# Cross-attention with cosine scores and a routed feed-forward layer: a rebuilt beginning, row transposes by DMA in the output stage, and a stacked rank product

## The chip, the cores and the metric

One core of a Trainium2 chip runs the whole program. The metric is the device time of one execution in microseconds (us), given as the median of three runs.

## What is computed

The reference, cut to what matters (layer norms, biases and the reshapes are left out):

```python
def xattn(q, k, v):                       # k and v are the same context
    f_q, f_k, f_v = proj(q), proj(k), proj(v)          # layer norm, then w_in, 8 heads of 128
    dots = einsum('hqnd,hqmd->hqnm', f_q, f_k)
    cosine_sim = dots / (norm(f_q)[..., :, None] * norm(f_k)[..., None, :])
    q_ratio = 2.0 * minimum(q_var, 1.0) / (q_var + 1.0)    # k_ratio alike
    var_component = einsum('hqn,hqm->hqnm', q_ratio, k_ratio)
    decorr_scale = exp(-5.0 * norm(off_diagonal(feat_corr(f_q))) / (D * D))
    weights = softmax(small_net(mean(f_q), mean(f_k)))     # cw, vw, ww of each head
    mixed = cw * cosine_sim + vw * cosine_sim * decorr_scale + ww * var_component
    return einsum('hqnm,hqmd->hqnd', mixed, f_v) @ w_out.T + b_out
x = x + xattn(layernorm(x), ctx, ctx)     # x: 32 x 100 x 512, ctx: 32 x 722 x 512
x = x + layernorm(x) @ W[idx] + b[idx]    # idx from logits and a Gumbel draw
```

There is no softmax over the keys, so per batch and head a matrix of keys times values (128x128) stands for the scores, and the part with the variances is of rank one.

## The kernel before

Every engine has its program written out by hand; what orders the work is each engine's own list and the waits on semaphores. Rows go in tiles of 128 (25 tiles of x, QT; 182 tiles of the context, NKT). A product of single precision is made of three half-precision matmuls (`split_product`, L221 to L223: high times high, high times low, low times high), and a tile's 512 columns of input come to TensorE transposed.

The stages, in order of time:

- **Beginning (about 0 to 54 us).** SP loads the weights `w_in` in four pairs of heads with two tiles of x between them (L456 to L467), then the output weights, then the routed layer's rows (L473 to L478), whose index is computed first on DVE and ACT. POOL multiplies each head's weights by the layer norm's gain (L648), ACT takes the last column off (L1195 to L1199), DVE folds the bias (L1517) and takes each head's largest entry (L1536, L1541). POOL makes one maximum of 128 partitions (`partition_all_reduce`, L650), DVE makes a power of two of it (L166 to L169), TensorE transposes the weights (L866), and ACT and DVE write them as high and low halves (L1164, L1493). Then the first tile of x is projected.
- **Query tiles (to about 250 us).** For tile i: DVE moments and ACT normalise (L1325, L1026), ACT high half (L1032), POOL low half (L543) and a running sum of rows (L538), two DMA transposes on SP's queue (L485, L487), 24 matmuls in two halves, statistics of the heads on DVE (L235), hats on DVE (L1362), their transposes on TensorE (L747) and the correlations (L759, L760). x has two row slots. In step 0 POOL subtracts the routed layer's last row (L621), in step 3 POOL makes the routed layer's maximum with a second `partition_all_reduce` (L668).
- **Key tiles (to about 1480 us).** The same projection, then the products of keys and values (L807, L809), gathered per batch in PSUM, copied out by ACT (L1122), made symmetric and applied to the hats (L834). A tile that holds the end of one batch and the beginning of the next has a second piece (`straddles`, 20 of them), whose rows ACT masks (L1113).
- **Seam (to about 1520 us).** The small net, the scales of the output weights, the rank product (L949).
- **Output tiles (25, to the end).** Per tile 24 matmuls of the heads, three for the rank part (a second group of three in one tile), DVE residual and moments (L1459 to L1471), ACT normalise (L1143), four transposes of the normalised rows on TensorE (L213), high and low halves out of PSUM (L1149, L1475), twelve matmuls of the routed layer, DVE finish (L1481), store (L1153).

The order of TensorE in an output tile, which the change touches:

```python
for h in range(H):
    split_product(OO[k], P, uh[:, k, h, :], ul[:, k, h, :], wo(wh, h), wo(wl, h), h == 0, False)
    if h == HH and has(i - 1):
        out_turn(i - 1, 1 - k)          # four transposes
for g in groups:                        # rank part
    last = split_product(OO[k], P, zh[:, k, g, :], zl[:, k, g, :], rh[:, g, :], rl[:, g, :], False, g == groups[-1])
if has(i - 1):
    out_routed(i - 1, 1 - k)            # twelve matmuls
```

Of the kernel before, what the change touches and what calls it, by code (L numbers as in the profile page):

```python
# [29 lines left out]
XS = 16.0  # L30
QR_SCALE = 64.0
# [4 lines left out]
def build(nc, x, ctx_1024, ln_g, ln_b, w_in, wp_w1, wp_b1, wp_ln_g, wp_ln_b, wp_w2, wp_b2,  # L36
# [37 lines left out]
    MID = SPLIT // P  # L74
    assert QT * P == NR and NG == 2 and NR - G1 == QG and QT % 2 == 1 and MID % 2 == 0 and NKT % CB == 2 and len(begins) == 2

# [4 lines left out]
    with ExitStack() as ctx:  # L81
# [3 lines left out]
        def sem(name):  # L85
# [24 lines left out]
        cf = sb("cf", [P, 28])  # L110
# [17 lines left out]
         OMAX, OP, OS, UMAX, UP, US, O_INV, TMP, EPS_1, WMAXP, WCOL, FMAXP, OMAXP, HALF) = range(28)  # L128
# [35 lines left out]
        def power_of_two(eng, link, m, p, inv, scale):  # L164

            link(eng.tensor_scalar(m, m, 1e-30, None, ALU.max))  # L166
# [7 lines left out]
        w_g = qu[:, :, 2 * DIM:3 * DIM]  # L174
        g_bc, b_bc, junk = (qu[:, n, DIM:2 * DIM] for n in range(3))
        last_col, bias_col = qu[:, 3, DIM:DIM + H], qu[:, 3, DIM + H:DIM + 2 * H]
        w_top = qu[:, 3, DIM + 2 * H:DIM + 3 * H]
# [9 lines left out]
        WP2 = H // 2  # L187
# [3 lines left out]
        (dve_step, w_bias, w_gain, w_neg, w_sub, w_max, w_all, w_power, w_alpha, wt_pe, wt_hi, wt_lo, ot_pe, ot_act, small_pe, small_act,  # L191
         f_sub, f_max, f_all, f_power, f_scaled, f_sc, f_hi, f_lo, o_max, o_top, o_all) = (sem(n) for n in (
             "dve_step w_bias w_gain w_neg w_sub w_max w_all w_power w_alpha wt_pe wt_hi wt_lo ot_pe ot_act small_pe small_act "
             "f_sub f_max f_all f_power f_scaled f_sc f_hi f_lo o_max o_top o_all").split())

        W_BANKS = (*banks[1:8], banks[4])
# [74 lines left out]

        def has(i):
            return 0 <= i < QT

        def either(query, key, i, k):
# [3 lines left out]
            else:  # L279
# [18 lines left out]
        xin = cv.f32(2 * DIM).rearrange("p (r d) -> p r d", r=2)  # L298
        at_cin = cv.at
        cin = cv.f32(CB * DIM).rearrange("p (t d) -> p t d", t=CB)  # L300
# [5 lines left out]
        q_ld = [sem("q_ld0"), sem("q_ld1")]  # L306
        q_th = [sem("q_th0"), sem("q_th1")]
        (q_bn, q_mv, q_std, q_rinv, q_aff, q_xhat, q_acc, q_hi, q_lo, q_proj, q_stats, q_sq, q_ss, q_nrm, q_rc, q_hat,
         q_qch, q_qcl, q_qcq, q_tr, q_trc, q_fc, q_part, q_parts, q_rden, q_r) = (sem("q_" + n) for n in (
             "bn mv std rinv aff xhat acc hi lo proj stats sq ss nrm rc hat "  # L310
# [26 lines left out]
        (k_bn, k_mv, k_std, k_rinv, k_aff, k_xhat, k_hi, k_lo, k_proj, k_stats, k_sq, k_ss, k_nrm, k_nmax, k_rt, k_rc,  # L337
         k_khi, k_klo, k_part, k_parts, k_rden, k_rstep, k_r, k_m, k_mev, k_sum, k_u, k_uev) = (sem("k_" + n) for n in (
             "bn mv std rinv aff xhat hi lo proj stats sq ss nrm nmax rt rc "
# [33 lines left out]
        def one(b):  # L373
# [17 lines left out]
        batch_of = cv.f32((QT + 1) * BH).rearrange("p (i b) -> p i b", b=BH)  # L391
# [32 lines left out]
        yTl = cv.f16(DIM).rearrange("p (c n) -> p c n", c=CH)  # L424
        cv.at = at_free
# [4 lines left out]
        zf = cv.f32(NG * P).rearrange("p (g b k) -> p g b k", g=NG, k=H)  # L430
        zh = cv.f16(2 * NG * P).rearrange("p (s g n) -> p s g n", s=2, g=NG)
        zl = cv.f16(2 * NG * P).rearrange("p (s g n) -> p s g n", s=2, g=NG)
        ld_bo = sem("ld_bo")
        b_ld, b_st = [sem("b_ld0"), sem("b_ld1")], [sem("b_st0"), sem("b_st1")]
        (b_uh, b_ul, b_o, b_resb, b_x1, b_bn, b_mv, b_std, b_rinv, b_aff, b_xhat, b_xT, b_hi, b_lo, b_f, b_x2) = (
            sem("b_" + n) for n in "uh ul o resb x1 bn mv std rinv aff xhat xT hi lo f x2".split())
        OO, B_XT, FF, ZT = banks[4:6], banks[6], (banks[3], banks[7]), banks[2]
        z_f, z_t, z_h, z_l = (sem("z_" + n) for n in "f t h l".split())

        def groups_of(i):  # L440

            return (0,) * (i <= MID) + (1,) * (i >= MID)
# [8 lines left out]
        with nc.Block() as block:  # L451
            @block.sync
            def _(sp):
# [1334 lines left out]
```

## Time and profile before

| what | us |
|---|---|
| median of 3 runs | 1744.28 (1743.51 to 1744.36) |
| the profiled execution | 1745.49 |
| its span, first to last instruction | 1743.8 |
| TensorE busy | 1669.9 (96%) |
| VectorE (DVE) busy | 1362.6 (78%) |
| GpSimd (POOL) busy | 1235.0 (71%) |
| ScalarE (ACT) busy | 1100.3 (63%) |

The profile gives for each engine when its instructions began, how long one took, and what ended the idle time ahead of them. PE is TensorE, PEld its loads of the stationary operand, SPq and ACTq the queues that issue DMAs. The end of a matmul is modelled, so consecutive matmuls overlap in it: the time of one is the distance of two starts. The granted clock (PEclk) is a share of 2.4 GHz; 0.5 is the other level, 1.2 GHz.

### The profile page before, as it was taken

The page shows a single profiled execution, that of the slowest core. Times are in us where ns is not written, and L with a number is a line of the kernel's source. Part 1 is how long each engine was busy: PE and PEld are TensorE (multiplying, and loading weights), DVE is VectorE, ACT ScalarE, POOL GpSimd, SP SyncE. Part 2 cuts the span into 40 slices and gives each one's busy share as a digit, 9 for nine tenths or more (in the row PEclk, how much of TensorE's full clock was granted, in tenths as well). Part 3 has the DMA queues.
Part 4 walks back from the last instruction along what each step waited for, and adds up shares of the span by engine and source line. Part 5 has one row for each costly group of instructions (what it writes and reads, how often), then busy time and mean ns, then how long its engine had stood idle before and what let it go on. Part 6 is the DMA issues. An engine that isn't in the chain of part 4 may idle for free.

```text
span 1743.8 us, 37870 instructions
## 1 busy us (share of the span) xinstructions
PE 1669.9 (96%) x10900; PEld 951.8 (55%) x10900; DVE 1362.6 (78%) x5368; ACT 1100.3 (63%) x3204; POOL 1235.0 (71%) x3141
## 2 busy tenths in 40 slices
PE   2889999999999999999999999999999999999998
PEld 1445555555555555555555555555555565444444
DVE  6567778788888888888888888888888888666665
ACT  4566666676767776767677676767776766433332
POOL 4455548988888888888888888888888888212111
PEclk9989999999999999999999999999999999999999
DMA  6223333433333333333333333333333332011111
GB/s 169 64 55 76 74 73 71 76 83 77 82 77 78 79 80 79 81 79 80 80 79 80 77 82 77 83 75 84 74 80 80 79 76 58 19 55 55 61 61 43
DMA packets 264627, 130.29 MB, mean 75 GB/s; under 512 B 228874, under 2 KB 229029, under 8 KB 264420
## 3 DMA queue, kind: packets, MB, share of 16 engines
q1 hardware_dynamic: 260672, 121.06, 30.2%
q10 hardware_dynamic: 3748, 6.82, 1.0%
q8 instruction: 88, 1.44, 0.3%
q14 instruction: 119, 0.97, 0.2%
HBM read 67.12 MB, written 6.55 MB: 42 GB/s over the span
## 4 chain that ended last, share of the span: by engine, by line
PE 79%; ACT 6%; DVE 6%; issue 4%; POOL 4%; DMA 0%; ACTq 0%; POOLq 0%; DVEq 0%
PE bank L221 21%; PE bank L222 20%; PE bank L223 20%; PE bank L807 5%; PE bank L809 4%; PE bank L834 3%; ACT scratch L1107 2%; DVE hb L235 2%; PE bank L823 1%; PE bank L747 1%; ACT scratch L1122 1%; ACT scratch L1113 1%; DVE scratch L1420 1%; PE bank L213 1%; PE bank L949 1%
## 5 line engine op out<-in xcount | busy, mean ns | idle before, releaser
L221 PE MATMUL bank<-wh,scratch 128*128 128x512 f16 (+2 forms) x1856 | 706.5, 381 | 14.4 <-DMA scratch<-scratch 11.6
L222 PE MATMUL bank<-wl,scratch 128*128 128x512 f16 (+2 forms) x1856 | 706.4, 381 | 0.0
L223 PE MATMUL bank<-wh,scratch 128*128 128x512 f16 (+2 forms) x1856 | 706.0, 380 | 0.0
L1107 ACT ACTIVATE scratch<-bank,rc 128x128 f16<-128x128 f32 (+2 forms) x1456 | 395.1, 382 | 49.4 <-DVE rc L1412 49.4
L1420 DVE SCALAR_TENSOR_TENSOR scratch<-bank,rc,scratch 128x128 f16<-128x128 f32 (+2 forms) x1456 | 390.6, 341 | 40.7 <-ACT scratch L1107 40.3
L235 DVE BATCH_NORM_STATS2 hb<-bank 128x6 f32<-128x128 f32 (+1 forms) x1656 | 352.0, 277 | 51.1 <-PE bank L223 47.3
L591 POOL TENSOR_TENSOR scratch<-scratch,cf 128x512 f16<-128x512 f16 (+1 forms) x364 | 374.8, 1047 | 16.8 <-ACT scratch L1107 15.4
L223 PEld LDWEIGHTS bank<-wh,scratch 128*128 128x128 f16 (+2 forms) x1856 | 185.3, 100 | 217.8 <-issue 3.3
L221 PEld LDWEIGHTS bank<-wh,scratch 128*128 128x128 f16 (+2 forms) x1856 | 186.6, 101 | 187.2 <-DMA scratch<-scratch 15.3
L222 PEld LDWEIGHTS bank<-wl,scratch 128*128 128x128 f16 (+2 forms) x1856 | 185.3, 100 | 169.6 <-issue 3.5
L561 POOL TENSOR_TENSOR scratch<-xh,scratch 128x512 f16<-128x512 f32 (+1 forms) x182 | 210.5, 1157 | 15.3 <-ACT scratch L1081 15.3
L807 PE MATMUL bank<-scratch 128*128 128x132 f16 (+3 forms) x1616 | 207.6, 220 | 11.3 <-ACT scratch L1122 9.5
L809 PE MATMUL bank<-scratch 128*128 128x130 f16 (+3 forms) x1616 | 207.2, 220 | 0.0
L807 PEld LDWEIGHTS bank<-scratch 128*128 128x128 f16 (+3 forms) x1616 | 157.1, 97 | 45.7 <-issue 26.3
L809 PEld LDWEIGHTS bank<-scratch 128*128 128x128 f16 (+3 forms) x1616 | 156.8, 97 | 20.6 <-issue 0.9
L1072 ACT ACTIVATE xh<-scratch,aff 128x511 f32<-128x511 f32 (+1 forms) x182 | 156.9, 862 | 0.5 <-DVE aff L1391 0.5
L1086 ACT ACTIVATE hb<-hb 128x16 f32<-128x16 f32 (+1 forms) x182 | 40.5, 222 | 180.6 <-DVE hb L235 180.6
L614 POOL TENSOR_TENSOR scratch<-scratch,qr 128x128 f32<-128x128 f32 x26 | 11.2, 432 | 172.5 <-PE bank L855 172.4
L1378 DVE BATCH_NORM_STATS2 bst<-scratch 128x6 f32<-128x512 f32 (+1 forms) x182 | 120.8, 664 | 13.3 <-DMA scratch<-in_ctx_dram 13.2
L1081 ACT ACTIVATE scratch<-xh 128x512 f16<-128x512 f32 (+1 forms) x182 | 114.7, 630 | 5.9
L1128 ACT ACTIVATE qu<-bank 128x400 f32<-128x400 f32 x64 | 32.2, 503 | 113.5 <-PE bank L834 113.5
L1407 DVE TENSOR_REDUCE ss<-hb 128x8 f32<-128x32 f32 (+1 forms) x182 | 33.7, 185 | 75.6 <-ACT hb L1086 75.6
(256 smaller groups left out, 2347.6 us busy)
## 6 DMA issues: line engine op xcount, KB each, us to landing
scratch<-in_ctx_dram SPq DMA_DIRECT2D x170, 256.0 KB
scratch<-in_x_dram SPq DMA_DIRECT2D x50, 256.0 KB, 2.5
scratch<-scratch SPq DMA_TRANSPOSE x414, 2.4
out_dram<-scratch ACTq DMA_DIRECT2D x25, 256.0 KB, 2.0
scratch<-in_ctx_dram SPq DMA_DIRECT2D x10, 236.0 KB
qu<-in_L_xattn_w_in_dram SPq DMA_DIRECT2D x4, 512.0 KB, 7.8
qu<-in_L_xattn_w_out_dram SPq DMA_DIRECT2D x1, 2048.0 KB, 10.8
qu<-in_L_ffn_W_dram SPq DMA_DIRECT2D x1, 768.0 KB
```

The lines of the kernel that those rows point to most:

```text
L221: nc.tensor.matmul(bank[0:n, :], hi, w_hi, start=start, stop=False, skip_group_check=True)
L222: nc.tensor.matmul(bank[0:n, :], hi, w_lo, start=False, stop=False, skip_group_check=True)
L223: return nc.tensor.matmul(bank[0:n, :], lo, w_hi, start=False, stop=stop, skip_group_check=True)
L235: last = nc.vector.bn_stats(hb[0:n, par, half * HH + k, :], bank[0:n, k * D:k * D + D])
L561: nc.gpsimd.tensor_tensor(xhl[0:n, k, :], xh[0:n, k, :], xhh[0:n, k, :], ALU.subtract).then_inc(k_lo, 1)
L591: nc.gpsimd.tensor_tensor(kq[0:n, k, hs, :], kh[0:n, k, hs, 2:RC], col(HALF, n).unsqueeze(2).to_broadcast([n, HH, D]), ALU.mult).then_inc( ...
L807: nc.tensor.matmul(bank[:, at + 2:at + MC], kq[0:hi, k, h, :], moving[:, 2:MC], start=(first and h % MB == 0), stop=False, skip_group_chec ...
L809: last = nc.tensor.matmul(bank[:, at:at + RC], kl[0:hi, k, h, :], moving[:, 0:RC], start=False, stop=end, skip_group_check=True)
L1072: nc.scalar.activation(xh[0:n, k, 0:DIM - 1], cin[0:n, T % CB, 0:DIM - 1], ACT.Identity, bias=aff[0:n, k, 1:2], scale=aff[0:n, k, 0:1]).th ...
L1107: last = nc.scalar.activation(kh[0:n, k, h, 2:RC], bank[0:n, n_h * D:n_h * D + D], ACT.Copy, scale=rc[0:n, k, h:h + 1])
L1378: nc.vector.bn_stats(bst[0:n, k, :], cin[0:n, T % CB, :]).then_inc(k_bn, 1)
L1420: last = nc.vector.scalar_tensor_tensor(out=kl[0:n, k, h, :], in0=bank[0:n, n_h * D:n_h * D + D], scalar=rc[0:n, k, h:h + 1], in1=kh[0:n, ...
```

## The change

- **Weight scale from a bound.** The scale of `w_in` comes from the largest raw weight times the largest gain (and the largest bias), so it needs the loads alone and not the products with the gain. The bias column is written into the weights by DVE, scaled by 1/64 (XB), and x's column of ones becomes 64 times larger for it.
- **Maxima over partitions on TensorE.** A transpose of the column of 128 maxima, a maximum on DVE, and a matmul with ones that spreads the result (`turn_tops`, `spread_top`) stand for the first two `partition_all_reduce`. The two at the seam stay.
- **Four row slots.** x has four row slots (XR), all loaded in the beginning, slot 0 after the first pair of heads; a slot is loaded again when its row is normalised. The transposes of tile i are issued in SP's step i.
- **Later work.** The routed layer's loads move from the beginning into SP's step 2 (behind the transposes of tile 2 and the load of tile 6); what is done on them goes into steps 3 to 16, a quarter at a time. The transposes of the output weights, and the copies that ACT makes of them, go one head a step into the query steps 2 to 9 and 3 to 10.
- **Keys.** TensorE does a tile's first projection ahead of the straddling tile's second piece.
- **Output tiles.** The normalised rows are split into high and low on ACT and DVE in SBUF and transposed by two DMAs on SP's queue (the last tile as before on TensorE); the routed layer's eight matmuls of the high half come before the four of the low half. The rank part works on groups of 4 batches instead of 16: high, low and high rows of 32 (batch, head) pairs are stacked on 96 partitions, against stacked rows of the rank product, so that one matmul stands for three. A tile has one group, seven tiles have two, tile 0 has the three matmuls on 32 partitions. 24 small DMAs stack the rank product's rows.

The diff, cut to its core:

```diff
             @block.sync
                 for n in range(WP2):
                     sp.dma_start(w_raw[:, 2 * n:2 * n + 2, :], w_heads[:, 2 * n:2 * n + 2, :]).then_inc(ld_w[n], 16)
-                    if n in (1, 2):
-                        sp.dma_start(xin[:, n - 1, :], xf[rows(n - 1), :]).then_inc(q_ld[n - 1], 16)
+                    for i in ((0,), (), (), (1, 2, 3))[n]:
+                        sp.dma_start(xin[:, i, :], xf[rows(i), :]).then_inc(q_ld[i], 16)
...
-                sp.wait_ge(route_idx, 1)
-                idx = sp.value_load(r_idx[0:1, 0:1], min_val=0, max_val=n_ops - 1)
-                sp.dma_start(f_raw[:, 0:CH - 1, :], f_rows[:, 0:CH - 1, :]).then_inc(ld_f, 16)
-                sp.dma_start(f_raw[0:P - 1, CH - 1, :], f_rows[0:P - 1, CH - 1, :]).then_inc(ld_f, 16)
-                sp.dma_start(f_raw[P - 1:P, CH - 1, :], ffn_b[bass.ds(idx, 1), :]).then_inc(ld_f, 16)
-                sp.dma_start(f_last, f_last_row.partition_broadcast(P)).then_inc(ld_f, 16)
-                sp.wait_ge(ld_zero, 1)
-                sp.dma_start(f_last3[0:P - 1, :], f_last_row.partition_broadcast(P - 1)).then_inc(ld_f, 16)
...
+                def load_routed():
+                    sp.wait_ge(route_idx, 1)
...
                 def query_step(i, k):
-                    if i >= 2:
-                        sp.wait_ge(q_xhat, i - 1)
-                        sp.dma_start(xin[:, k, :], xf[rows(i), :]).then_inc(q_ld[k], 16)
-                        query_turn(i - 2, k)
+                    if has(i + 2):
+                        query_turn(i, k)
+                    if has(i + XR):
+                        sp.wait_ge(q_xhat, i + 1)
+                        sp.dma_start(xin[:, i % XR, :], xf[rows(i + XR), :]).then_inc(q_ld[i % XR], 16)
+                    if i == 2:
+                        load_routed()
...
+                def routed_turn(i):
+                    wait(sp, b_f, i)
+                    sp.wait_ge(b_hi, i + 1)
+                    sp.dma_start_transpose(out=yTh, in_=yh).then_inc(b_thh, 16)
+                    sp.wait_ge(b_lo, i + 1)
+                    sp.dma_start_transpose(out=yTl, in_=yl).then_inc(b_thl, 16)
+                def stack_rank_rows(g):
+                    half, q = g // PER, g % PER
+                    src = slice(q * FR, q * FR + FR)
+                    sp.wait_ge(x_rl, half + 1)
+                    for part, rows_of in ((0, rh), (1, rh), (2, rl)):
+                        sp.dma_start(rs[part * FR:part * FR + FR, g, :], rows_of[src, half, :]).then_inc(ld_rs[stack_of(g)], 16)
                 def out_step(i, k, groups):
+                    if i == 1:
+                        sp.wait_ge(x_rb, NG)
+                        stack_rank_rows(0)
+                    if i == 2:
+                        for g in range(1, PER):
+                            stack_rank_rows(g)
+                    if 3 <= i < 3 + NF - PER:
+                        stack_rank_rows(PER + i - 3)
                     wait(sp, b_resb, i - 1)
                     sp.dma_start(res[:, k, :], xf[rows(i), :]).then_inc(b_ld[k], 16)
+                    if has(i - 1):
+                        routed_turn(i - 1)
...
             @block.gpsimd
                 for h in range(H):
                     pool.wait_ge(ld_w[h // 2], 16)
                     pool.tensor_tensor(w_g[:, h, :], w_raw[:, h, :], g_bc, ALU.mult).then_inc(w_gain, 1)
-                pool.wait_ge(w_max, 1)
-                pool.partition_all_reduce(col(WMAX), col(WMAXP), P, RMAX).then_inc(w_all, 1)
+                    if h == H - 3:
+                        query_low(0, 0)
+                query_low(1, 1)
...
-                    if i == 3:
-                        pool.wait_ge(f_max, 1)
-                        pool.partition_all_reduce(col(FMAX), col(FMAXP), P, RMAX).then_inc(f_all, 1)
...
             @block.tensor
+                def turn_tops(ready, tops, done):
+                    pe.wait_ge(ready, 1)
+                    nc.tensor.transpose(TOPS, tops, ident[:, :]).then_inc(done, 1)
+                def spread_top(ready, top, done):
+                    pe.wait_ge(ready, 1)
+                    nc.tensor.matmul(TOP, ones[0:1, :], top, start=True, stop=True, skip_group_check=True).then_inc(done, 1)
...
+                turn_tops(w_max, col(WMAXP), w_tops)
+                turn_weights(0, range(CH - 1))
+                spread_top(w_bound, cf[0:1, WTOP:WTOP + 1], w_all)
+                turn_weights(0, (CH - 1,))
+                turn_weights(1, range(CH - 1))
                 query_proj(0, 0, 0)
+                pe.wait_ge(w_power, 1)
+                turn_weights(1, (CH - 1,))
                 query_proj(0, 0, 1)
...
                 def key_step(T):
+                    key_proj(T, 0)
                     if T - 3 in straddles:
                         key_outer(T - 3, 1)
-                    key_proj(T, 0)
...
                         split_product(OO[k], P, uh[:, k, h, :], ul[:, k, h, :], wo(wh, h), wo(wl, h), h == 0, False)
-                        if h == HH and has(i - 1):
-                            out_turn(i - 1, 1 - k)
...
-                    for g in groups:
-                        last = split_product(OO[k], P, zh[:, k, g, :], zl[:, k, g, :], rh[:, g, :], rl[:, g, :], False, g == groups[-1])
+                    for s, (g, t) in enumerate(groups):
+                        pe.wait_ge(ld_rs[stack_of(g)], 16 * 3 * (1, PER - 1, PER)[stack_of(g)])
+                        last = nc.tensor.matmul(OO[k][:, :], zs[0:3 * FR, k, s, :], rs[0:3 * FR, g, :], start=False, stop=(s == len(groups) - 1),
+                                                skip_group_check=True)
...
             @block.vector
                     if has(i - 2):
                         out_finish(i - 2, k)
                     out_residual(i, k)
                     out_moments(i, k)
+                    if i < QT - 1:
+                        out_low(i, k)
```

How the change moves instructions shows best on SP's queue after the loads of the beginning. In these rows `qu` holds the routed layer's rows and `scratch` the rows and transposes of x; before:

```order
L467 DMA qu<-in_L_xattn_w_out_dram 128x4x1024
...
L473 DMA qu<-in_L_ffn_W_dram 128x3x512
...
L474 DMA qu<-in_L_ffn_W_dram 127x512
...
L475 DMA qu<-in_L_ffn_b_dram 1x512
...
L476 DMA qu<-in_L_ffn_W_dram 128x512
L478 DMA qu<-in_L_ffn_W_dram 127x512
L492 DMA scratch<-in_x_dram 128x512
L485 DMA_TRANSPOSE scratch<-scratch 128x4x128
L487 DMA_TRANSPOSE scratch<-scratch 128x4x128
```

and now, from the transposes of tile 2 on:

```order
L501 DMA_TRANSPOSE scratch<-scratch 128x4x128 [waits q_hi,q_proj]
L503 DMA_TRANSPOSE scratch<-scratch 128x4x128 [waits q_lo]
L522 DMA scratch<-in_x_dram 128x512 [waits q_xhat]
L507 TENSOR_LOAD qu [waits route_idx]
...
L510 DMA qu<-in_L_ffn_W_dram 128x3x512
...
L511 DMA qu<-in_L_ffn_W_dram 127x512
...
L513 DMA qu<-in_L_ffn_W_dram 128x512
L515 DMA qu<-in_L_ffn_W_dram 127x512 [waits ld_zero]
L501 DMA_TRANSPOSE scratch<-scratch 128x4x128 [waits q_hi,q_proj]
```

The routed layer's five loads stood ahead of the first transposes, and stand now between those of tile 2 and those of tile 3.

On TensorE in an output tile (`fh` and `fl` are the routed layer's weights, `scratch<-` the rank part, `ident` the transposes), before:

```order
L855 MATMUL bank<-ident,scratch 128x128
...
L213 MATMUL bank<-ident,xh 128x128 x4
...
L221 MATMUL bank<-scratch 128x512
L222 MATMUL bank<-scratch 128x512
L223 MATMUL bank<-scratch 128x512
L221 MATMUL bank<-fh,scratch 128x512
L222 MATMUL bank<-fl,scratch 128x512
L223 MATMUL bank<-fh,scratch 128x512
```

and now:

```order
L920 MATMUL bank<-ident,scratch 96x128 [waits z_l,z_f]
...
L1085 MATMUL bank<-scratch 128x512 [waits ld_rs2,z_l]
L905 MATMUL bank<-fh,scratch 128x512 [waits b_thh,b_x2]
L906 MATMUL bank<-fl,scratch 128x512
...
L912 MATMUL bank<-fh,scratch 128x512 [waits b_thl]
```

The four transposes and two of the three matmuls of the rank part are gone, and the routed matmuls wait for DMAs (b_thh, b_thl).

## Rows read from the trace of the kernel before

**Rows 1.** The page, busy time and share of the span of each engine

```profile
PE 1669.9 (96%) x10900; PEld 951.8 (55%) x10900; DVE 1362.6 (78%) x5368; ACT 1100.3 (63%) x3204; POOL 1235.0 (71%) x3141
```

**Rows 2.** Windows: length, then busy us of PE, PEld, DVE, ACT, POOL, PEclk, DMA share, GB/s

```profile
45.00:112.00 67.00, 53.56 (x317) 30.34 (x318) 37.07 (x134) 39.06 (x85) 34.15 (x68) 0.94 0.24 56
345.00:1480.00 1135.00, 1125.94 (x7755) 659.21 (x7754) 953.03 (x4137) 797.81 (x2515) 975.70 (x2587) 1.00 0.35 79
```

**Rows 3.** Waits of PE, the whole span: total us, times, longest

```profile
PE bank L221 <- DMA scratch<-scratch: 11.6, 1, 11.6
PE bank L807 <- ACT scratch L1122: 9.5, 20, 1.5
```

**Rows 4.** Timeline of the beginning: start, us, engine, line, operation [idle before it]

```profile
8.06 0.20 ACT L1195 ACTIVATE qu<-qu 128x1 f32<-128x1 f32 x1 [1.42 <-POOL qu L648]
...
17.36 0.41 SPq L473 DMA_DIRECT2D qu<-in_L_ffn_W_dram  x1
...
24.52 9.69 SPq L492 DMA_DIRECT2D scratch<-in_x_dram  x1
...
27.42 0.38 POOL L650 PARTITION_ALL_REDUCE cf<-cf  x1 [8.63 <-DVE cf L1543]
...
29.41 5.47 DVE L1493 SCALAR_TENSOR_TENSOR wl<-bank,cf,wh 128x512 f16<-128x512 f32 x8
...
37.21 1.25 POOL L538 TENSOR_TENSOR acc_q<-acc_q,xh 128x512 f32<-128x512 f32 x1 [9.41 <-issue]
...
43.84 0.69 DVE L1325 BATCH_NORM_STATS2 bst<-scratch 128x6 f32<-128x512 f32 x1 [8.96 <-DMA scratch<-in_x_dram]
...
45.01 0.61 PE L221 MATMUL bank<-wh,scratch 128*128 128x512 f16 x1 [11.64 <-DMA scratch<-scratch]
```

**Rows 5.** Timeline of PE: hats' transposes of tile 3 (both halves), 6 and 7

```profile
89.87 1.11 PE L747 MATMUL bank<-ident,scratch 128*128 128x128 f32 x4 [6.61 <-DVE scratch L1362]
...
95.05 0.60 PE L747 MATMUL bank<-ident,scratch 128*128 128x128 f32 x4
...
119.51 0.66 PE L747 MATMUL bank<-ident,scratch 128*128 128x128 f32 x4
...
126.63 0.66 PE L747 MATMUL bank<-ident,scratch 128*128 128x128 f32 x4
```

**Rows 6.** Groups by line, 0 to 60 us: busy us, mean ns

```profile
L1197 ACT ACTIVATE qu<-qu 128x511 f32<-128x511 f32 x8 | 5.8, 721 | 0.3
```

**Rows 7.** Windows (columns of rows 2) during a 127-row load and a 118-row load

```profile
28.00:30.00 2.00, 0.00 (x0) 0.00 (x0) 1.74 (x9) 1.40 (x4) 0.00 (x0) 1.00 0.07 26
340.00:342.00 2.00, 1.26 (x15) 0.76 (x13) 0.76 (x4) 1.62 (x8) 1.76 (x7) 1.00 0.13 49
```

**Rows 8.** Line L485 from 30 to 130 us: landing of the high halves' transposes

```profile
DMA to landing us min/median/max: 2.4/3.3/10.2
```

**Rows 9.** The page, DMA issues: transposes of the whole run, median us to landing

```profile
scratch<-scratch SPq DMA_TRANSPOSE x414, 2.4
```

**Rows 10.** Timeline of PE, two output tiles: transposes, then the next matmuls

```profile
1531.15 0.60 PE L213 MATMUL bank<-ident,xh 128*128 128x128 f32 x4
...
1540.12 0.60 PE L213 MATMUL bank<-ident,xh 128*128 128x128 f32 x4
1540.55 0.38 PE L221 MATMUL bank<-wh,scratch 128*128 128x512 f16 x1
1540.77 0.38 PE L222 MATMUL bank<-wl,scratch 128*128 128x512 f16 x1
```

**Rows 11.** Timeline of POOL, DVE and ACT in one output tile

```profile
1538.79 1.27 POOL L606 TENSOR_TENSOR scratch<-scratch 128x512 f32<-128x512 f32 x1
1538.84 2.30 DVE L1452 SCALAR_TENSOR_TENSOR scratch<-qu,cf,scratch 128x1024 f16<-128x1024 f32 x1 [1.92 <-ACT scratch L1134]
...
1543.35 0.75 DVE L1459 SCALAR_TENSOR_TENSOR scratch<-bank,cf,scratch 128x512 f32<-128x512 f32 x1 [0.61 <-PE bank L223]
...
1545.91 0.81 ACT L1143 ACTIVATE xh<-scratch,aff 128x511 f32<-128x511 f32 x1 [0.48 <-DVE aff L1471]
```

More of the change, by code:

```diff
@@ L853, in out_turn_ratios, with turn_weights @@
                     wait(pe, z_l, i)
-                    for g in groups:
-                        last = nc.tensor.transpose(ZT[:, (2 * k + g) * P:(2 * k + g) * P + P], zf[:, g].rearrange("p b k -> p (b k)"), ident[:, :])
+                    for s in range(len(groups)):
+                        at = (2 * k + s) * P
+                        last = nc.tensor.transpose(ZT[0:3 * FR, at:at + P], zf[:, s].rearrange("p c b k -> p (c b k)"), ident[:, :])
                     last.then_inc(z_t, 1)
-                def turn_weights(n):
-                    half, c = n // CH, n % CH
-                    if n == 7:
-                        pe.wait_ge(wt_lo, 4)
+                def turn_weights(half, chunks):
@@ new lines, in turn_weights @@
+                        for c in chunks:
+                            last = nc.tensor.transpose(W_BANKS[half * CH + c][:, k * P:k * P + P], w_g[:, half * HH + k, c * P:c * P + P],
+                                                       ident[:, :])
+                            if k == HH - 1:
+                                last.then_inc(wt_pe, 1)
+                def turn_tops(ready, tops, done):
+                    pe.wait_ge(ready, 1)
+                    nc.tensor.transpose(TOPS, tops, ident[:, :]).then_inc(done, 1)
@@ L1191, in _, with less_last @@
                 link(nc.scalar.activation(r_g, r_g, ACT.Ln, scale=-1.0))
[L1193 removed]
+                def less_last(h):
                     act.wait_ge(w_gain, h + 1)
@@ L1300, in _ @@
                     nc.scalar.activation(rh[:, g, :], RB[g][:, :], ACT.Copy, scale=wrow).then_inc(x_rh, 1)
+                for h in range(H):
+                    nc.scalar.activation(wo(wh, h), woT[:, h, :], ACT.Copy, scale=aw[:, 0, h:h + 1]).then_inc(x_woh, 1)
+                rank_high(0)
+                rank_high(1)
                 def out_step(i, k, groups):
@@ new lines, in _ @@
+                for n in range(WP2):
+                    dve.wait_ge(ld_w[n], 16)
+                    last = v.tensor_reduce(w_top[:, n:n + 1], w_raw[:, 2 * n:2 * n + 2, :], AX.XY, ALU.max, apply_absolute_value=True)
+                    if n == 1:
+                        query_moments(0, 0)
+                link(last)
+                v.tensor_reduce(col(WMAXP), w_top, AX.X, ALU.max).then_inc(w_max, 1)
+                query_affine(0, 0)
+                dve.wait_ge(ld_g, 16)
+                dve.wait_ge(ld_b, 16)
@@ new lines, in _ @@
+                link(v.tensor_reduce(cf[0:1, TMP:TMP + 1], TOPS, AX.X, ALU.max))
+                v.tensor_tensor(cf[0:1, WTOP:WTOP + 1], cf[0:1, GMAX:GMAX + 1], cf[0:1, TMP:TMP + 1], ALU.mult).then_inc(w_bound, 1)
+                fold_bias(0)
+                dve.wait_ge(w_all, 1)
+                power_of_two(v, chain(dve, w_power), col(WMAX), col(WP), col(WS), 1.0, TOP)
+                for h in range(1, HH):
+                    fold_bias(h)
+                query_moments(1, 1)
+                for n in range(CH):
+                    weights_low(n)
+                    if n == 1:
+                        query_affine(1, 1)
@@ L1542, in _ @@
-                link(last)
-                v.tensor_reduce(col(WMAXP), w_top, AX.X, ALU.max).then_inc(w_max, 1)
-                dve.wait_ge(w_all, 1)
-                power_of_two(v, chain(dve, w_power), col(WMAX), col(WP), col(WS), 1.0)
+                for n in range(CH, 2 * CH):
+                    weights_low(n)
+                query_moments(2, 0)
                 alpha = chain(dve, w_alpha)
```

439 lines of the change are left out of this document (239 added, 200 removed).

## The prediction

> **What bounds the kernel now.** The page comes first: TensorE is busy 96% of the span, DVE 78% [rows 1]. So the question is where TensorE idles, and which of its work goes. The windows say where: in the key tiles it is busy 1125.9 of 1135 us; from 45 to 112 us only 53.6 of 67, at a granted clock of 0.94 [rows 2]; and ahead of 45 us it hardly works, since its first projection starts at 45.01 [rows 4]. The list of its waits names two that the change aims at: 11.6 us for the DMA that brings the first transposed rows, and 20 waits of 9.5 us in all for ACT's copy of a batch's matrix (L1122), one at each straddling tile [rows 3].
>
> The timeline shows what made the first projection late [rows 4]. The weights are ready at 34.9 (L1493 from 29.41, 5.47 us). But POOL, which made the maximum at 27.42 in 0.38 us by the record, does nothing for another 9.4 us and only then gets to the rows' sums (37.21) and low halves. And SP is stuck: its load of row tile 2 (L492) takes 9.69 us to issue and lands at 43.84, behind the routed layer's five loads, whose first was issued at 17.36. The windows say why: from 28 to 30 us the DMA share is 0.07 at 26 GB/s, so one engine of 16 works. Two of the five loads have 127 rows. A context load of 118 rows runs on two engines, 0.13 and 49 GB/s [rows 7]; 127 has no divisor but one. At 26 GB/s, 254 KB take 9.8 us, both loads 19.5. Transposes queue behind them: landing is 2.4 us as a rule [rows 9] and 10.2 at worst [rows 8]. Later TensorE waits 6.61 us ahead of tile 3's hats, where POOL makes the second maximum, and then runs at the lower level for a while: 5.18 us from 89.87 to 95.05 for what takes 3.09 in a calm step [rows 5].
>
> **The change, part by part.** *Keys.* One projection half, 12 matmuls of 0.216 us, now stands between the two engines' meeting points; that is 2.6 us of cover over waits of 0.48 on average [rows 3]. The least gain would be nothing, if another wait stood right behind. But TensorE's whole idle time in the key tiles is 9.1 us [rows 2], about what this wait alone makes there, so nothing is close behind. I take 9.5.
>
> *Output tiles.* A tile takes 8.97 us from transposes to transposes; its four transposes take 0.43, one more (the ratios) 0.11, which leaves 8.43 for 39 matmuls, 0.216 each [rows 10]. TensorE was never idle in these steps, so what leaves it is gained, as long as the others keep up. The rank part goes from 78 matmuls to 34: 44 x 0.216 = 9.5. Transposes of 24 tiles: 24 x 0.43 = 10.3. Six more transposes of ratios: -0.7. Together 19.1. A step is then 8.1 us.
>
> What is late next is the chain from a tile's residual to its transposed rows. From the residual to the normalising it is 2.56 us, then 0.81 [rows 11], about 0.65 for the half-precision copy, a DMA of 2.4 [rows 9]: 6.4. The cover is the former tile's twelve routed matmuls and the next tile's 25 with a transpose, 8.1. DVE makes it tighter. Its low part of the heads (L1452) took 2.30 us where it fell on POOL's 1.27 [rows 11]; the new subtraction comes under POOL too, so the residual will begin about 0.7 late. That leaves 3.3 us for the DMA, against 2.4. If DVE met POOL's work in full every time, its own round would be about 8.45 and the gain 24 x 0.5 = 12; that is the lower end. Tile 0 has no routed matmuls ahead of it, so 6.4 + 0.3 meets 5.5 and costs 1.3 once. The 24 stacking DMAs stand on SP's queue ahead of row loads that are needed a step later, and cost nothing while the transposes keep their 0.9 us of room. I take 18.
>
> The Trainium skill weighs in on this part. In "VectorE: DVE Perf Modes", section "The three transpose paths", a 128x128 transpose by DMA takes 1309 ns against 390 on TensorE; four in a row would be 5.2 us (an estimate from that page). By it the step would grow to 10 us and the whole come out at 1750; the trace has 2.4 us for all four, and the sum goes by that.
>
> *Beginning.* I follow one mark, the hats' first transposes of tile 6, at 119.51 before; from there a step is 7.12 us [rows 5] in both. ACT now sets the pace of the weights: from 8.06 on, eight times 0.20 + 0.72 [rows 4, 6] is 7.4; seven scalings of some 0.68 (as DVE's, 5.47 / 8 [rows 4]) 4.8; two tiles normalised and copied 2.9; a table load and two roots about 2: 17. It waits about 1.5 for the scale (loads through at about 12, then maxima, bound and power: 19), about 2 for tile 1's moments behind three folds of the bias, and about 5 for the last chunk behind the first projection half, which I expect at the lower level as it follows idle time. The last low part of the weights is then written at about 35.5, no earlier than before. But the rows of x are there already: low halves on POOL come before the maximum that is gone, so tile 0's second half ends at about 38.
>
> Tile 2's turn: moments, constants and index on DVE 3.2, normalise and copy 1.5, POOL's low half 1.2, two transposes and a load issued 3, the index read 1. The routed loads begin at about 44. And here is what the change pays: they now stand between the transposes of tile 2 and of tile 3. Before, the first issue to the landing of what stood behind took 43.84 - 17.36 = 26.5 us [rows 4], about one of it on output weights. The same loads give 44 + 25.5 = 69.5 for tile 3's rows. TensorE gets to tile 3 at 38 + two steps of 7 + 0.4 + waits for hats of some 4.4 = 57, and idles 12.5 us. Then 2.6 of projection, 0.9 of correlations and 2.1 for the lower clock (5.18 - 3.09 [rows 5]) bring tile 2's hats at 75.1; four steps of 7.12 + 0.43 (a head of output weights in each) make 105.3, and three more heads are still to come, 1.3. So the mark stands at 106.6, 12.9 earlier. Both ends: if one-engine loads alone count, 19.5 + 2, it is 17; if they wait the 26.5 and the start is 2 later, 9. The removed second maximum is in this sum. The rest of the beginning (routed rows spread over steps 3 to 16, one ACT copy and one POOL subtraction a step) is taken as hidden: the calm steps before tiles 6 and 7 show no wait of TensorE [rows 5], and the largest addition to another engine is 1.3 us a step; were that not covered, four steps of it would cost 5, inside the range.
>
> **Sum.** 9.5 + 18 + 12.9 = 40.4. The profiled execution took 1745.5, 1.2 over the median of 1744.28; 1705.1 for its like, and 1704 against the median. Its own range: 1699 (9.5 + 19 + 17) to 1716 (8 + 11 + 9).
>
> **Rivals.** *A: the routed loads hold nothing up.* If transposes overtake them, or they spread over engines when nothing else runs, TensorE starts tile 3 at 57 without loss of clock, and the mark comes at 57 + 3.5 + 30.2 + 1.3 = 92: 27.5 gained, 1689. For it: tile 3's rows are ready early, and the 26.5 us were seen once only. Against it: share 0.07 for long, and 10.2 us for a transpose in just that stretch. 0.22.
>
> *B: the first maximum wasn't POOL's trouble.* If the 9.4 us after it come from something that stays, the first low halves move as much, the routed loads begin at 53 and the mark at 116: 1713. Against it: TensorE's wait of 6.61 us [rows 5] stands behind the second maximum, too. 0.06.
>
> *C: slower.* Output transposes share DMA engines with row loads, stores and stacking. They decide beyond 3.3 us of landing: each us over it costs 24, so that at 5.0 all of the 40 is given back, and at the 10.2 seen in the beginning [rows 8] it would be 24 x 6.9 = 165 more, 1869. Against it: 2.4 in the middle of 414 [rows 9], with the DMA share at 0.35 in the key tiles [rows 2], more than the output tiles will have. 0.05.
>
> **How the numbers follow.** Forecast 0.65, A 0.22, B 0.06, C 0.05, others 0.02. The range from 1686 to 1716 holds the forecast with its bounds, A and B. A measurement here tells 0.2%, 3.5 us, from no change. Forecast, A and B are all faster by more: 0.94 with a little off; same 0.03; slower 0.03, the larger part of C.
>
> **What would show it.** An output step of 8.1 us (8.4 with two groups) and no transposes L213 but the last; no wait of TensorE on L1122; POOL without the gap of 9 us; SP's first transposes of tile 3 issued some 10 us late, TensorE idle for about 12 us near 57 to 70 and then at 1.2 GHz. A mark of tile 6 near 92 instead of 107 says A; waits of TensorE for transposes in every output tile say C; an output step near 8.45 with DVE behind says that DVE is the next bound.

## The result, and the profile after

The changed kernel takes 1718.24 us (median of 4 runs, 1716.73 to 1720.15), beside 1744.32 for the kernel before in the same session: a ratio of 0.985, interval 0.9833 to 0.9867. It is faster by 26 us where 40 were forecast, and lies 2 us outside the range. The profiled execution took 1716.98, of which the span is 1715.3, so 28.5 less than the span before.

The page of the changed kernel: busy time and share of each engine, and the DMA transposes with their number and median us to landing.

```profile
PE 1642.7 (96%) x10772; PEld 934.7 (54%) x10772; DVE 1347.5 (79%) x5371; ACT 1101.5 (64%) x3196; POOL 1234.9 (72%) x3144
...
scratch<-scratch SPq DMA_TRANSPOSE x462, 2.5
```

TensorE is busy 27 us less than in [rows 1]. The 48 new transposes land in 2.5 us, beside 2.4 in [rows 9]. The windows (columns as in [rows 2]) show that it idles more in the beginning than before, and less in the key tiles:

```profile
45.00:112.00 67.00, 47.65 (x314) 27.87 (x313) 36.09 (x128) 31.67 (x73) 29.98 (x66) 0.89 0.42 71
335.00:1460.00 1125.00, 1122.50 (x7744) 657.56 (x7743) 946.98 (x4127) 801.67 (x2522) 972.71 (x2588) 1.00 0.36 79
```

Its waits over the whole span (total us, times, longest) say on what:

```profile
PE bank L228 <- DMA scratch<-scratch: 14.3, 1, 14.3
PE bank L957 <- ACT woT L1256: 8.9, 7, 1.3
PE bank L802 <- DVE scratch L1457: 8.2, 6, 2.7
PE bank L862 <- POOL scratch L642: 3.4, 5, 0.9
...
PE bank L905 <- DMA scratch<-scratch: 2.1, 2, 1.2
```

The wait on ACT's copy of a batch's matrix [rows 3] is gone. The one wait of 14.3 for transposes was forecast. The seven on L1256, ACT's copy of a head of output weights, were not. SP's queue in the beginning shows what makes the 14.3 (start, duration; a long issue is SP held up):

```profile
43.53 0.41 SPq L510 DMA_DIRECT2D qu<-in_L_ffn_W_dram  x1
44.12 0.31 SPq L511 DMA_DIRECT2D qu<-in_L_ffn_W_dram  x1
44.61 5.01 SPq L512 DMA_DIRECT2D qu<-in_L_ffn_b_dram  x1
49.80 0.36 SPq L513 DMA_DIRECT2D qu<-in_L_ffn_W_dram  x1
50.26 0.23 SPq L515 DMA_DIRECT2D qu<-in_L_ffn_W_dram  x1
50.59 10.79 SPq L501 DMA_TRANSPOSE scratch<-scratch  x1
61.43 4.62 SPq L503 DMA_TRANSPOSE scratch<-scratch  x1
```

L511 and L515 are the two loads of 127 rows, L501 and L503 the transposes of tile 3, which stand directly behind and are held 15 us in all. TensorE's timeline goes on from there, with most matmuls in between left out: hats' transposes (L802) twice a tile, output weights (L957) once a step.

```profile
55.18 0.60 PE L802 MATMUL bank<-ident,scratch 128*128 128x128 f32 x4
70.49 0.61 PE L228 MATMUL bank<-wh,scratch 128*128 128x512 f16 x1 [14.28 <-DMA scratch<-scratch]
75.47 0.61 PE L802 MATMUL bank<-ident,scratch 128*128 128x128 f32 x4
78.51 0.60 PE L802 MATMUL bank<-ident,scratch 128*128 128x128 f32 x4
80.38 0.63 PE L957 MATMUL bank<-ident,qu 128*128 128x128 f32 x4 [1.27 <-ACT woT L1256]
84.32 0.61 PE L802 MATMUL bank<-ident,scratch 128*128 128x128 f32 x4
...
89.22 0.63 PE L957 MATMUL bank<-ident,qu 128*128 128x128 f32 x4 [1.27 <-ACT woT L1256]
...
161.50 0.66 PE L802 MATMUL bank<-ident,scratch 128*128 128x128 f32 x4 [1.22 <-DVE scratch L1457]
...
169.89 0.66 PE L802 MATMUL bank<-ident,scratch 128*128 128x128 f32 x4 [1.22 <-DVE scratch L1457]
```

Tile 2's hats begin at 75.47, tile 3's at 84.32: a step of 8.85, not 7.55. Steps 12 to 15 have a wait of 1.22 each. From tile 16 on a step is 7.12 in both kernels, so that tile is the better mark for the whole beginning. Three marks cut each trace into beginning, key tiles with the seam, and output tiles:

| kernel | median us | ratio to before | hats of tile 16 at | from there to the first residual | first to last residual |
|---|---|---|---|---|---|
| before | 1744.32 | | 190.69 | 1327.9 | 213.59 |
| changed | 1718.24 | 0.9850 | 193.78 | 1313.7 | 196.89 |
| changed, again (e10) | 1720.91 | 0.9864 | 193.91 | 1317.8 | 197.20 |
| e1, loads 112 + 15 | 1701.48 | 0.9757 | 175.73 | 1316.9 | 197.19 |
| e9, loads 113 + 14 | 1719.89 | 0.9856 | 192.18 | 1317.7 | 197.26 |
| e2, early copy | 1709.93 | 0.9816 | 183.77 | 1314.8 | 197.37 |
| e3, routed rows on POOL | 1713.38 | 0.9833 | 188.92 | 1315.8 | 196.38 |
| e4, e1 + e2 + e3 | 1687.30 | 0.9684 | 160.62 | 1315.4 | 196.43 |
| e5, before, loads 112 + 15 | 1741.57 | 0.9980 | 185.95 | 1327.9 | 213.59 |
| e6, before, key order | 1735.37 | 0.9940 | 191.27 | 1318.0 | 213.59 |
| e7, all-reduce put back | 1725.65 | 0.9889 | 199.54 | 1316.8 | 197.09 |
| e8, transposes on TensorE | 1728.62 | 0.9900 | 194.25 | 1317.1 | 204.79 |

So the rebuilt beginning lost 3.1 us, the middle gained 14.2, the output tiles 16.7.

### The profile page after: what moved, and what is told of

Its sections match the earlier page's. It is cut to its first block, busy times and chain, and to the rows that moved or that the text cites. A ratio compares the mean times of both kernels' runs of the same rounds, so it can differ in the third digit from the quotient of the medians.

```text
span 1715.3 us, 37743 instructions
## 1 busy us (share of the span) xinstructions
PE 1642.7 (96%) x10772; PEld 934.7 (54%) x10772; DVE 1347.5 (79%) x5371; ACT 1101.5 (64%) x3196; POOL 1234.9 (72%) x3144
## 3 DMA queue, kind: packets, MB, share of 16 engines
q1 hardware_dynamic: 287936, 128.14, 33.2%
## 4 chain that ended last, share of the span: by engine, by line
PE 87%; DVE 4%; ACT 2%; DMA 2%; POOL 2%; issue 1%; SPq 1%; POOLq 0%; ACTq 0%; DVEq 0%
PE bank L228 22%; PE bank L229 22%; PE bank L230 22%; PE bank L862 5%; PE bank L864 5%; PE bank L889 3%; PE bank L878 2%; PE bank L802 1%; PE bank L912 1%; PE bank L905 1%; PE bank L906 1%; DMA scratch<-scratch 1%; DVE scratch L1515 1%; DMA scratch<-in_ctx_dram 1%; PE bank L815 1%
## 5 line engine op out<-in xcount | busy, mean ns | idle before, releaser
L228 PE MATMUL bank<-wh,scratch 128*128 128x512 f16 (+2 forms) x1856 | 705.8, 380 | 19.6 <-DMA scratch<-scratch 14.3
L242 DVE BATCH_NORM_STATS2 hb<-bank 128x6 f32<-128x128 f32 (+1 forms) x1656 | 347.5, 278 | 62.1 <-PE bank L230 61.4
L620 POOL TENSOR_TENSOR scratch<-xh,scratch 128x512 f16<-128x512 f32 (+1 forms) x182 | 210.1, 1155 | 13.1 <-ACT scratch L1162 13.0
L862 PEld LDWEIGHTS bank<-scratch 128*128 128x128 f16 (+3 forms) x1616 | 157.1, 97 | 29.5 <-issue 10.3
L665 POOL TENSOR_TENSOR scratch<-scratch 128x512 f32<-128x512 f32 x25 | 31.6, 1266 | 126.3 <-DMA scratch<-in_x_dram 126.3
```

The lines of the kernel that those rows point to most:

```text
L228: nc.tensor.matmul(bank[0:n, :], hi, w_hi, start=start, stop=False, skip_group_check=True)
L242: last = nc.vector.bn_stats(hb[0:n, par, half * HH + k, :], bank[0:n, k * D:k * D + D])
L620: nc.gpsimd.tensor_tensor(xhl[0:n, k, :], xh[0:n, k, :], xhh[0:n, k, :], ALU.subtract).then_inc(k_lo, 1)
L862: nc.tensor.matmul(bank[:, at + 2:at + MC], kq[0:hi, k, h, :], moving[:, 2:MC], start=(first and h % MB == 0), stop=False, skip_group_chec ...
```

## The experiments

**e1 and e9: is it the 127 rows?** Both cut the two loads in the same way, at different rows:

```diff
-sp.dma_start(f_raw[0:P - 1, CH - 1, :], f_rows[0:P - 1, CH - 1, :]).then_inc(ld_f, 16)
+for r0, r1 in ((0, 112), (112, P - 1)):          # e9: 113
+    sp.dma_start(f_raw[r0:r1, CH - 1, :], f_rows[r0:r1, CH - 1, :]).then_inc(ld_f, 16)
...
-sp.dma_start(f_last3[0:P - 1, :], f_last_row.partition_broadcast(P - 1)).then_inc(ld_f, 16)
+for r0, r1 in ((0, 112), (112, P - 1)):          # e9: 113
+    sp.dma_start(f_last3[r0:r1, :], f_last_row.partition_broadcast(r1 - r0)).then_inc(ld_f, 16)
```

> The changed kernel with its two routed loads of 127 rows each cut into one of 112 and one of 15 rows; nothing else differs. Theory (a load whose rows have no divisor but one runs on one DMA engine, and the transposes of tile 3 queue behind it): SP's waits of 5.0, 10.8 and 4.6 us from 44.6 on shrink to about 1 each, TensorE's wait of 14.3 us ahead of tile 3 falls to under 3, and the time falls by 12 to 14, to 1704 to 1706. Rival (any loads between the two tiles' transposes hold them up, by their bytes or by SP's issuing): the wait stays above 10 and the time above 1714.

> The changed kernel with its two routed loads of 127 rows each cut into one of 113 and one of 14 rows, as in the run with 112 and 15 but for one row. 113 has no divisor but one, 14 rows can go to 14 engines. Theory (a load whose rows have no divisor but one runs on one DMA engine): 226 KB twice on one engine at 26 GB/s are 17.4 us instead of 19.5, so TensorE's wait ahead of tile 3 is 11 to 13 and the time 1714 to 1717, within 4 of the changed kernel. Rival (it was the cutting as such, smaller loads or more of them, that let the transposes through): the wait is under 3 and the time near 1702.

With 112 rows SP's queue runs through (e1, same view as above), and the transposes of tile 3 are issued in 1.2 us each:

```profile
43.49 0.92 SPq L512 DMA_DIRECT2D qu<-in_L_ffn_W_dram  x2
...
45.46 0.84 SPq L517 DMA_DIRECT2D qu<-in_L_ffn_W_dram  x2
46.40 1.23 SPq L501 DMA_TRANSPOSE scratch<-scratch  x1
47.68 1.25 SPq L503 DMA_TRANSPOSE scratch<-scratch  x1
```

The wait of 14.3 falls to 0.9, tile 16 comes 18.05 earlier, and the time falls by 16.7, more than expected. With 113 rows, one more, all is as without the cut (e9, the loads and transposes on SP, then TensorE's wait):

```profile
43.66 4.28 SPq L512 DMA_DIRECT2D qu<-in_L_ffn_W_dram  x2
...
49.24 8.65 SPq L517 DMA_DIRECT2D qu<-in_L_ffn_W_dram  x2
57.98 1.22 SPq L501 DMA_TRANSPOSE scratch<-scratch  x1
59.26 4.33 SPq L503 DMA_TRANSPOSE scratch<-scratch  x1
```

```profile
PE bank L228 <- DMA scratch<-scratch: 13.8, 1, 13.8
```

The number of rows decides, not the size or the number of loads. The Trainium skill, "DMA: Bandwidth & Descriptors", section "Why a DMA increments its semaphore by 16 and not by 1", says that a DMA takes the largest number of engines up to 16 that divides the slowest dimension of both its sides; by that 127 and 113 rows run on one engine and 112 on 16. These traces agree: in the windows the DMA share (next to last figure) is 0.07, one engine of 16, at 26 GB/s while the loads run in the changed kernel (48 to 50 us) and in e9, and near 1 in e1. First e9, then e1:

```profile
54.00:58.00 4.00, 0.27 (x3) 0.03 (x1) 3.16 (x12) 2.54 (x7) 2.18 (x8) 1.00 0.07 26
...
44.00:48.00 4.00, 4.00 (x23) 2.14 (x21) 2.22 (x12) 2.61 (x10) 3.30 (x7) 1.00 0.96 293
```

The expectation for e9 was a little low, in the wait (11 to 13 us) and in the time (1714 to 1717, measured 1719.89).

**e2: the copy of the output weights.** TensorE turns head i - 2 at the end of step i into one PSUM bank and must first see head i - 3 copied out of it. ACT copied that one only at the end of its own step i, behind the copies of the hats that TensorE had just turned. The edit copies a head in the step in which it is turned:

```diff
-if 3 <= i < 3 + H:
-    out_weights(i - 3)
+if 2 <= i < 2 + H:
+    out_weights(i - 2)
```

> The changed kernel with ACT's copy of a head of output weights done in the step in which TensorE turns that head (steps 2 to 9) and no longer in the step behind it. Theory (TensorE's single bank for these heads makes it wait 1.2 us in each of eight steps, until ACT has copied the head before): the eight waits on that copy, 10.1 us in all, vanish, steps 3 to 10 go from 8.85 to about 7.6, and the time falls by 8 to 10, to 1708 to 1710. Rival (ACT's own round of these steps takes 8.8 us, so the wait moves to the hats): steps stay above 8.5 and the time above 1715.

The waits on that copy are gone, steps are 7.60 (TensorE's timeline of e2, most matmuls left out):

```profile
83.00 0.66 PE L802 MATMUL bank<-ident,scratch 128*128 128x128 f32 x4
...
86.52 0.60 PE L957 MATMUL bank<-ident,qu 128*128 128x128 f32 x4
90.60 0.66 PE L802 MATMUL bank<-ident,scratch 128*128 128x128 f32 x4
```

Tile 16 comes 10.0 earlier. The time fell by 8.3, or by 5.9 by the two ratios to the kernel before (0.0034 x 1744); why less, e10 tells.

**e3: the routed rows' scaling and copy.** ACT's two operations a chunk go to POOL, over eight steps:

```diff
-if 12 <= i < 12 + CH:                       # ACT
-    routed_high((i - 12,))
...
-if 13 <= i < 13 + CH:                       # POOL
-    routed_low((i - 13,))
+if 12 <= i < 12 + 2 * CH and i % 2 == 0:
+    routed_scale((i - 12) // 2)
+    routed_high((i - 12) // 2)
+if 12 <= i < 12 + 2 * CH and i % 2 == 1:
+    routed_low(((i - 12) // 2,))
```

> The changed kernel with ACT's scaling and half-precision copy of the routed rows (two operations a step in steps 12 to 15) put on POOL, spread over steps 12 to 19. Theory (ACT has no room in these steps, so its 1.2 us a step make TensorE wait 1.22 for the hats in four steps): the four waits of 4.9 us in all vanish and the time falls by 4 to 5, to 1713 to 1714. Rival (the waits come from something else there, or POOL's added work makes others as long): no more than 1 us less, or slower.

The waits for the hats fall from 8.2 us in six to 3.3 in two, and tile 16 comes 4.86 earlier:

```profile
PE bank L813 <- DVE scratch L1466: 3.3, 2, 2.7
```

The time is 4.9 lower, as expected, but by the ratios 3.0, with intervals that overlap; it is the mark in the trace that shows the gain.

In the changed kernel ACT was busy only 35.18 of the 50 us from 145 to 195; it is not without room, as the theory had it. But the two operations (L1261, L1264) stand ahead of the squares of the tile's statistics (L1117). DVE stands idle 1.56 us for those before it can go on to the hats, and TensorE waits 1.22 for the hats (ACT and DVE in the changed kernel):

```profile
158.07 0.63 ACT L1264 ACTIVATE fh<-qu 128x512 f16<-128x512 f32 x1
158.61 0.21 ACT L1117 ACTIVATE hb<-hb 128x16 f32<-128x16 f32 x1
...
158.85 0.19 DVE L1443 TENSOR_REDUCE ss<-hb 128x8 f32<-128x32 f32 x1 [1.56 <-ACT hb L1117]
```

**e4: the three together.**

> The three edits together: the routed loads cut into 112 and 15 rows, ACT's copy of the output weights a step earlier, and the routed rows' scaling and copy on POOL over steps 12 to 19. Theory (three separate waits on TensorE's path): the gains add up to 25 to 29, a time of 1689 to 1693, and the hats' first transposes of tile 6 begin at 88 to 91 instead of 110.9. Rival (they cover one another: without the stall ahead of tile 3 other engines are late in the next steps): the sum falls short by over 6, a time above 1698.

Tile 16 comes 33.2 earlier, beside 18.05 + 10.0 + 4.86 = 32.9: they do not cover one another. Tile 6's hats begin at 87.72. From 45 to 112 us TensorE is now never idle (windows of e4):

```profile
45.00:112.00 67.00, 66.99 (x463) 40.83 (x461) 51.67 (x180) 47.79 (x108) 40.87 (x93) 1.00 0.42 94
```

At 1687.30 us (ratio 0.9684, interval 0.967 to 0.970) this version is ahead of both kernels, by a little more than expected.

**e5 to e7: what held the beginning before.** e5 makes the cut of e1 in the kernel before; e6 swaps two calls in its key step; e7 puts a maximum over partitions on POOL, which nobody reads, into the changed kernel:

```diff
-if T - 3 in straddles:                      # e6
-    key_outer(T - 3, 1)
 key_proj(T, 0)
+if T - 3 in straddles:
+    key_outer(T - 3, 1)
...
-    if h == H - 3:                          # e7
-        query_low(0, 0)
+pool.wait_ge(w_max, 1)
+pool.partition_all_reduce(col(FP), col(WMAXP), P, RMAX)
+query_low(0, 0)
```

> The kernel before with its two routed loads of 127 rows each cut into one of 112 and one of 15 rows. Theory (the loads on one DMA engine cost it little, since POOL does nothing until 37.2 and the low halves start only there): the first projection comes from 45.0 to 42 or 43, and the time falls by 1 to 4, to 1739 to 1742 where the kernel before has 1743. Rival (the loads alone made the first projection late): it starts near 36 and the time falls by 8 or more.

> The kernel before with one edit: in each key step the first half of the projection is issued ahead of the straddling tile's second piece. Theory (that half covers the 20 waits for ACT's copy of a batch's matrix): the waits of 9.5 us vanish and the time falls by 9 to 10, to 1733 to 1734. Beside it, TensorE's clock between the key tiles and the output tiles (0.54 and 0.72 in two stretches before, 1.00 in both after): if the changed kernel's gain there comes from the key order, its stretches are at 1.00 here and the time falls by 12 to 13; if it comes from POOL's shorter masks, they stay. Rival (another wait stands right behind): under 4 us.

> The changed kernel with a maximum over partitions on POOL (a partition_all_reduce whose result nobody reads) put where the kernel before had one: behind the eight products of the weights and ahead of the first two low halves. Theory (POOL does nothing for some 9 us after that instruction, whatever waits): the instruction starts near 20, the first low half near 29 instead of 16.2, the first projection near 33 instead of 28.1, and the time rises by 2 to 6, to 1719 to 1723. Rival (the 9.4 us in the kernel before came from something else): the low half starts by 22, the first projection does not move and the time stays within 1 us of 1717.

e5: the first projection starts at 40.59 instead of 45.01, earlier than the 42 to 43 expected; tile 16 comes 4.7 earlier and the time falls by 3.5. Before, the loads cost little, as they ran while POOL stood still. e6: the 20 waits are gone and the middle is 9.9 shorter, 9.7 in time. The clock between key and output tiles did not come with it: the second of the two pieces of the rank product shown under e10 takes 3.26 us here, as before. e7: on POOL's timeline the instruction is 0.38 us by the record, but POOL, done with the products at 16.82, is idle for 5.65 ahead of it and 7.11 behind it:

```profile
22.47 0.38 POOL L709 PARTITION_ALL_REDUCE cf<-cf  x1 [5.65 <-issue]
29.96 2.26 POOL L602 TENSOR_TENSOR scratch<-xh,scratch 128x512 f16<-128x512 f32 x2 [7.11 <-issue]
```

The first projection moves to 33.64 and tile 16 by 5.8. So in the changed kernel this maximum would cost some 6 us of the beginning. The time rose by 7.4, over the 2 to 6 expected; the rest is again between key and output tiles.

**e8: the output transposes back on TensorE.** `routed_turn` on SP goes, and in the step of tile i:

```diff
+if h == HH and has(i - 1):                  # TensorE
+    out_turn(i - 1, 1 - k)
...
+out_high_turned(i - 1)                      # ACT, for every tile
-out_high(i, k)
...
+out_low_turned(i - 1)                       # DVE, for every tile
-out_low(i, k)
```

> The changed kernel with the normalised rows of every output tile turned on TensorE again (four transposes of 0.43 us a tile, ACT and DVE splitting them out of the bank), as in the kernel before; the shorter rank product stays. Theory (TensorE's time is what both parts saved, 9 us by the transposes and 8 by the rank product): an output step goes from 8.2 to 8.6 and the time rises by 8 to 10, to 1725 to 1727. Rival (DVE's round or the chain to the transposed rows bounds the changed kernel's output step, and the transposes by DMA bring little): it rises by under 4.

The residual of the first and the last tile (L1554 in the changed kernel, L1549 in e8), on DVE's timeline of either:

```profile
1507.51 0.75 DVE L1554 SCALAR_TENSOR_TENSOR scratch<-bank,cf,scratch 128x512 f32<-128x512 f32 x1
...
1704.40 0.75 DVE L1554 SCALAR_TENSOR_TENSOR scratch<-bank,cf,scratch 128x512 f32<-128x512 f32 x1 [2.56 <-PE bank L1085]
```

```profile
1511.31 0.75 DVE L1549 SCALAR_TENSOR_TENSOR scratch<-bank,cf,scratch 128x512 f32<-128x512 f32 x1
...
1716.10 0.75 DVE L1549 SCALAR_TENSOR_TENSOR scratch<-bank,cf,scratch 128x512 f32<-128x512 f32 x1 [0.18 <-PE bank L1080]
```

204.79 against 196.89: the transposes by DMA bring 7.9, and the rank product 213.59 - 204.79 = 8.8. A step is 8.53 in e8. The time rose by 10.4, of which 3.4 lie between key and output tiles.

**e10: the changed kernel again.** The first trace gained 4.3 us more in the middle than the key order explains, and none of the edits touches what was shorter there: pieces of the rank product, which took 3.60 and 3.25 us before and 1.9 after.

> The changed kernel once more, unaltered. Theory (the stretches at the lower clock between the key tiles and the output tiles fall where they fall, whatever the kernel): this profile may show one or two pieces of the rank product at 3.0 to 3.7 us instead of 1.9, with a span up to 4 us above 1715.3 and the beginning, the key tiles and the output tiles as they were. Rival (the shorter masks on POOL keep the clock up there): every piece of the rank product is near 1.9 again, as in the first profile.

The same two pieces in the first trace of the changed kernel, then in the second:

```profile
1479.99 1.96 PE L1027 MATMUL bank<-woT,scratch 128*128 128x512 f32 x4
...
1492.28 1.91 PE L1027 MATMUL bank<-woT,scratch 128*128 128x512 f32 x4
```

```profile
1480.87 3.64 PE L1027 MATMUL bank<-woT,scratch 128*128 128x512 f32 x4
...
1495.12 3.30 PE L1027 MATMUL bank<-woT,scratch 128*128 128x512 f32 x4
```

One program, two executions: the windows of the second give a granted clock of 0.53 and 0.52 there, the lower level (1.2 GHz), and the first 1.00. TensorE is idle in pieces ahead of both (0.3 to 1.3 us at a time), in nearly the same way in both traces. The span is 4.5 longer, a little more than expected. So this gain is not the change's; it also explains why the experiments' times moved by 1 to 4 us less or more than their marks, as the table's column of the middle shows (1314.8 to 1317.7 beside 1313.7). The middle without it gained 10.1, as in e6 with 9.9.

## Why the prediction was wrong, step by step

- **Key tiles, 9.5:** right in size; e6 alone gives 9.7 to 9.9. The fit is in part luck: TensorE's waits for POOL in these tiles rose a little, from 1.5 us to 3.4 in e6 (L583) and 3.1 in the changed kernel (L642), so the 20 waits must have cost more than the 9.5 that the profile gives them. By what is not shown.
- **Output tiles, 18:** measured 16.4 to 16.7. The rank product gave 8.8, which is 9.5 less 0.7 as forecast. The transposes gave 7.9 where 10.3 less the 1.3 of the start was taken. DVE as the next bound is not seen: a step is 196.89 / 24 = 8.20. TensorE waits for transposed rows (L905, L912) in two tiles; with both, 10.3 - 2.4 gives the 7.9. In tile 0 it is 1.17, near the 1.3 forecast. In tile 1 it is 0.92 + 0.35, where the stacking was to "cost nothing": ACT had the high half ready at 1518.30, but SP came to its transpose only at 1520.54, behind nine stacking DMAs and a row load. No run moved them; SP's queue in the changed kernel shows it:

```profile
1514.16 5.65 SPq L574 DMA_DIRECT2D scratch<-scratch  x9
1519.85 0.58 SPq L586 DMA_DIRECT2D scratch<-in_x_dram  x1
1520.54 1.21 SPq L564 DMA_TRANSPOSE scratch<-scratch  x1
```

- **Rows of tile 3, 12.5 us of idle time, tile 2's hats at 75.1:** right, for the reason given. They came after 14.28 at 75.47; e1 and e9 show that the loads on one engine make the wait. It cost more than its length: from the hats of tile 1 to those of tile 2 it is 23.35, and 7.41 in e1.
- **The step that failed:** "four steps of 7.12 + 0.43 (a head of output weights in each) make 105.3, and three more heads are still to come, 1.3". A head was priced by TensorE's own time for four transposes. The round trip to ACT through the one bank was left out: steps of 8.85. Four of them lead from 75.47 to the 110.86 at which the mark stands, and four more follow. Over the eight that is 10.0, by e2.
- **"The rest of the beginning ... is taken as hidden":** not hidden, 4.9 by e3. The bound of 5 for this case stood in the text, with no place in the sum. It was argued from waits in the trace of before; what had to be asked was what stands behind the new work on ACT, and who waits for that.
- Together 14.9 of the 16 us by which the beginning missed. The mark itself was badly chosen, too: at tile 6 the new work was not yet over.
- **Luck:** the 4 us or so that the clock gave between key and output tiles in the first trace were no part of the forecast, and they made the miss smaller. At e10's 1720.91 the time lies 5 us outside the range.
- **Rival A** (loads hold nothing up) fell: tile 6 at 92 appears, as 92.81, in e1, where the loads are cut. **Rival B** fell: the gap came from the maximum (e7). **Rival C** fell: landing stayed at 2.5, and not at the 5.2 estimated from the Trainium skill, "VectorE: DVE Perf Modes", section "The three transpose paths".

The range missed by two costs that both stood on ACT and of which the sum held nothing: one was not seen, the other was named, at 5, and taken as hidden.

## What to carry to other kernels

When work is moved into a running loop, price its round trip: with a single buffer the next piece waits until another engine has come to the copy in its own order, and that place in its list costs more than the operation (here a wait of 1.27 us a step for a copy of 0.59). An engine with 30% of idle time can still have no room at the one point where others wait. Before looking for a better place for a load, cut it so that its numbers of rows have a divisor of 16 or little less (here 112 and 15).

## What the runs showed that was not expected

- 112 + 15 rows against 113 + 14: 16.5 us of the beginning between two cuts that differ by one row.
- A maximum over partitions on POOL recorded with 0.38 us took 13.1 us of POOL's time in e7, 5.65 of it ahead and 7.11 behind. For the part ahead the Trainium skill, "GPSIMD Engine Reference", section "2.1 Instruction dispatch", has a load of code on the first call of some 6 us. The size agrees with the trace; that it is a load of code no trace here shows. Nor does it come at the first call only: it stands ahead of the second maximum of the kernel before, too, whose input was ready at 74.06, before POOL's work ahead of it was done:

```profile
86.51 0.38 POOL L668 PARTITION_ALL_REDUCE cf<-cf  x1 [5.94 <-issue]
93.94 0.20 POOL L245 TENSOR_TENSOR rsm<-hb 128x8 f32<-128x8 f32 x1 [7.05 <-issue]
```

- The idle time behind a maximum was 9.41 in the kernel before [rows 4], 9.35 in e6, which keeps the two loads of 127 rows, and 6.89 in e5, which differs from the kernel before only in their cut. So the loads on one engine beside it made it longer by some 2.5.
- The same program twice differed by 4.5 us of span through the clock between key and output tiles alone.
